# Experts stage: where the second half's routing stands in VectorE's and ScalarE's programs

**Profile.** One profiled execution on the slowest core, in us unless ns is written; L12 is line 12 of the kernel. 1 busy time (PEld: TensorE's weight loads), 2 busy tenths in 40 slices (PEclk: granted clock), 3 DMA queues, 4 the chain that ended last, 5 costly groups with the idle time before them and its releaser, 6 DMA issues. The chain is left out here.

```text
span 2302.5 us, 26545 instructions
## 1 busy us (share of the span) xinstructions
PE 1963.2 (85%) x9860; PEld 1428.3 (62%) x9860; DVE 1457.0 (63%) x3232; ACT 842.1 (37%) x1348; POOL 157.4 (7%) x147
## 2 busy tenths in 40 slices
PE   6988888798995888998989999899998974777786
PEld 4868777455553557586675866757577572455464
DVE  3667666223222577867778677776867764767666
ACT  2434434111111544344543535444354421333342
POOL 2011010100002000000000000000000002012010
PEclk8989899899996889999999999999999986777787
DMA  3000000500002120302102011030211102000000
GB/s 134 6 14 10 6 5 3 196 0 9 1 0 82 36 47 10 56 20 47 38 15 52 29 37 38 15 70 10 37 38 35 30 1 73 7 12 15 7 5 5
DMA packets 132528, 72.14 MB, mean 31 GB/s; under 512 B 109808, under 2 KB 122672, under 8 KB 131408
## 3 DMA queue, kind: packets, MB, share of 16 engines
q1 hardware_dynamic: 132400, 70.44, 11.8%
HBM read 57.13 MB, written 13.11 MB: 31 GB/s over the span
## 5 line engine op out<-in xcount | busy, mean ns | idle before, releaser
L1286 PE MATMUL c_bank<-c_Y,c_NP 128*128 128x128 f32 x1536 | 179.5, 277 | 20.9 <-ACT c_Y L1439 20.9
L1286 PEld LDWEIGHTS c_bank<-c_Y,c_NP 128*128 128x128 f32 x1536 | 174.9, 192 | 26.5 <-issue 26.5
L1604 DVE TENSOR_TENSOR c_Y<-c_V,c_bank 128x512 f32<-128x512 f32 x192 | 131.9, 687 | 85.9 <-PE c_bank L1286 85.9
L1542 DVE SCALAR_TENSOR_TENSOR c_cv<-c_pad,c_wcqk,c_cv 128x1024 f32<-128x1024 f32 x96 | 122.3, 1280 | 9.5 <-ACT c_cv L1416 8.7
L1210 PE MATMUL c_bank<-c_xT,c_wqk 128*128 128x512 f32 x256 | 118.5, 607 | 9.1 <-ACT c_zs L1435 5.5
L1542 DVE SCALAR_TENSOR_TENSOR c_cv<-c_pad,c_wcv,c_cv 128x1024 f32<-128x1024 f32 x96 | 122.5, 1283 | 4.9 <-ACT c_cv L1416 2.3
L1579 DVE SCALAR_TENSOR_TENSOR c_NP<-c_NP,c_cj,c_bank 128x256 f32<-128x256 f32 x256 | 104.8, 476 | 29.0 <-ACT c_NP L1445 29.0
L1278 PE MATMUL c_bank<-c_NP,c_Tb 128*128 128x256 f32 x512 | 122.1, 397 | 0.0
L1362 PE MATMUL c_bank<-c_wout,c_yT 128*128 128x256 f32 x512 | 121.7, 384 | 0.0
L1210 PE MATMUL c_bank<-c_xT,c_wv 128*128 128x512 f32 x256 | 111.9, 595 | 3.6 <-DVE c_acc L1632 3.6
L1167 POOL TENSOR_TENSOR c_V<-c_Y 128x512 f32<-128x512 f32 x32 | 39.9, 1247 | 1095.8 <-ACT c_Y L1439 1095.8
(11 more groups left out here) (406 smaller groups left out, 3922.3 us busy)
## 6 DMA issues: line engine op xcount, KB each, us to landing
b_wup<-b_in_wup SPq DMA_DIRECT2D x4, 1280.0 KB, 13.8
c_wqk<-c_in_wqk SPq DMA_DIRECT2D x9, 512.0 KB, 3.1
c_wv<-c_in_wv SPq DMA_DIRECT2D x8, 512.0 KB, 3.2
c_wz<-c_in_wz SPq DMA_DIRECT2D x8, 512.0 KB, 4.6
c_wout<-c_in_wout SPq DMA_DIRECT2D x8, 512.0 KB, 3.4
diagonal_blocks<-c_NP SPq DMA_DIRECT2D x64, 64.0 KB, 2.0
c_A<-diagonal_blocks SPq DMA_DIRECT2D x8, 512.0 KB, 3.6
c_NP<-no_blocks SPq DMA_DIRECT2D x32, 128.0 KB, 4.5
```

What stands on the lines that cost most here:

```text
L1286: last = pe.matmul(banks[n % 4][:, b * P:(b + 1) * P], lhsT(h, 4 * q + b), rhs(h, 4 * q + b), start=True, stop=True)
L1542: dve.scalar_tensor_tensor(cv[:, m % 2], pad[:, m % 2, :, t:t + S], w, cv[:, m % 2], ALU.mult, ALU.add)\
L1604: dve.tensor_tensor(rr(Y, h, q), rr(V, h, q), four(banks[n % 4][:, :]), ALU.subtract).then_inc(s["y_ready"], 1)
```

**Timings so far.**

| what | value |
|---|---|
| time, median of 3 runs | 2301.04 us (2299.54 to 2310.2) |
| the profiled execution: time, span | 2304.39 us, 2302.5 us |
| TensorE matmul busy | 1963.2 us (85%) |
| VectorE busy | 1457.0 us (63%) |
| ScalarE busy | 842.1 us (37%) |
| second half's routing on VectorE | 566.26 to 575.44 us |
| TensorE busy from 558 to 576 us | 10.13 us of 18.00 |
| mean granted TensorE clock | 0.905 |

**Computes.**

```python
def _L0_ffn_ref(hidden_states, w_gate, wg, wu, wd, sg, su, sd):
    ...
    logits = x @ w_gate.T
    probs = jax.nn.softmax(logits.astype(jnp.float32), axis=-1)
    top_w, top_i = jax.lax.top_k(probs, K)
    routing_weight = jnp.zeros((T, E), dtype=probs.dtype)
    routing_weight = routing_weight.at[jnp.arange(T)[:, None], top_i].add(top_w)
    g = jnp.einsum('th,ehi->tei', x, wg)
    u = jnp.einsum('th,ehi->tei', x, wu)
    act = jax.nn.silu(g) * u
    routed = jnp.einsum('te,tei,eih->th', routing_weight, act, wd)
    shared = jax.nn.silu(x @ sg) * (x @ su) @ sd
    ...
x = _layernorm(x + _L0_ffn_ref(x, ...), axis=-1)
```

**Modification.** VectorE's routing becomes a generator. For the first half it is run through at once. For the second half one step (one to two instructions) is issued behind each of the first half's chunks from chunk 3 on, thirteen in all. ScalarE's exponential for the second half is issued ahead of the first half's Silu of chunk 6. The two compares of a routing are now linked one after the other. Before the second half writes `parts`, VectorE waits for the first half's transposes.

```diff
+        NEXT_ROUTE = 3
...
-            for i in range(0, 2):
+            def exponentials(i):
+
                 act.wait_ge(s["route_step"], at(i, ROUTE, 2))
                 act.activation(prob[:, 0], prob[:, 0], ACT.Exp).then_inc(s["exp_ready"], 1)
+
+            for i in range(0, 2):
+                if i == 0:
+                    exponentials(0)
                 for t in range(ECH):
+                    if i == 0 and t == NEXT_ROUTE + 3:
+                        exponentials(1)
                     act.wait_ge(s["gate_ps"], at(i, ECH, t + 1))
...
-            for i in range(0, 2):
+            every = [P, HALF, EXPERTS, EXPERTS]
+
+            def route_half(i):
 
                 link = Linked(dve, s["route_step"], ROUTE, i)
                 mine = logits[:, bass.ds(i * HALF, HALF), :]
                 link(dve.tensor_reduce(col[:, 0, :], mine, AX.X, ALU.max))
+                yield
                 link(dve.tensor_tensor(prob[:, 0], mine, along(col[:, 0, :], EXPERTS), ALU.subtract))
+                yield
                 dve.wait_ge(s["exp_ready"], i + 1)
                 link(dve.tensor_reduce(col[:, 1, :], prob[:, 0], AX.X, ALU.add))
                 link(dve.reciprocal(col[:, 2, :], col[:, 1, :]))
+                yield
                 link(dve.tensor_tensor(prob[:, 1], prob[:, 0], along(col[:, 2, :], EXPERTS), ALU.mult))
-                every = [P, HALF, EXPERTS, EXPERTS]
+                yield
                 pj, pi = prob[:, 1].unsqueeze(2).broadcast_to(every), prob[:, 1].unsqueeze(3).broadcast_to(every)
-                link(dve.tensor_tensor(cmp_[:, 0], pj, pi, ALU.is_gt),
-                     dve.tensor_tensor(cmp_[:, 1], pj, pi, ALU.is_equal))
+                link(dve.tensor_tensor(cmp_[:, 0], pj, pi, ALU.is_gt))
+                yield
+                link(dve.tensor_tensor(cmp_[:, 1], pj, pi, ALU.is_equal))
+                yield
...
+                if i:
+                    dve.wait_ge(s["partsT_ps"], i)
                 link(dve.tensor_copy(parts[:, :, 0, :], route[:, 0]))
                 link(dve.tensor_tensor(route[:, 1], route[:, 0], parts[:, :, 0, :], ALU.subtract))
+                yield
...
                 dve.tensor_copy(parts[:, :, 2, :], route[:, 0]).then_inc(s["route_step"], 1)
+
+            for _ in route_half(0):
+                pass
+            for i in range(0, 2):
+                next_half = route_half(1) if i == 0 else iter(())
                 for n in range(ECH):
...
+                    if n >= NEXT_ROUTE:
+                        next(next_half, None)
+                for _ in next_half:
+                    pass
```

**Estimate beforehand.** TensorE was taken to set the time mid-half, except at the seam between halves. The wait's 7.87 us plus 3.17 us of clock gave 11.0, about 0.1 us against it, 10.9 net: 2290.0 us, range 2286.5 to 2293.5.

**Effect.** About level: a run takes 0.31% less time than it did.

| kernel | median | ratio to before, 95% interval |
|---|---|---|
| before | 2302.62 us (2298.74 to 2310.2, 14 runs) | |
| after | 2296.61 us (2288.31 to 2299.93, 14 runs) | 0.9969 (0.9957 to 0.9981) |

The change makes the kernel faster by 0.31%, which is 7.1 us of 2302.62 (4.4 to 9.9 us). By the plain medians it is 6.0 us. The forecast was a gain of 10.9 us and a time from 2286.5 to 2293.5 us, so the measured time lies above the range. The profiled execution of after took 2292.05 us with a span of 2290.1 us: it is one of the fastest of the 14, and reading its trace alone would make the change look too good.

What follows compares the result with a forecast made beforehand.

Steps and rivals of the forecast that it cites:

- 7.87 us go: Seam between the experts' halves: transposes follow chunk 1's matmuls at once, so TensorE's wait of 7.87 us for routing disappears.
- ScalarE doesn't hold them: At the seam: ScalarE's table load can be Silu's own, so two Silus finish before TensorE and the transposes needn't wait.
- The moved work should be hidden: Under the first half's chunks 3 to 15: routing steps, dearest 1.23 us, and the exponential's table loads fit idle VectorE and ScalarE.
- Gives back 7.91 - 4.74 = 3.17 us: Behind the seam, transposes to chunk 1's R matmul: with a short gap the clock stays at 2.4 GHz, saving 3.17 us.
- - 0.1: In the first half: the two compares no longer overlap, costing about 0.1 us against the gain.
- The start of the range: Whole kernel: the time before the change, from which the gain of 10.9 us led to the predicted 2290.0 us.

**Why the prediction was wrong.**

The main cause of the measured outcome is the one that was forecast: before, TensorE waited 7.87 us between the halves for VectorE's routing, and now it doesn't. A kernel that kept the hidden routing but made TensorE wait for a second one at the old place took 2305.29 us (ratio 1.0008 to before, against 0.9969 for the change), so the seam between the halves is worth 9.0 us. The direction was right; the size was not: 10.9 us were forecast and 7.1 measured (4.4 to 9.9). With the hidden steps moved to later chunks the ratio was 0.9968 (0.9958 to 0.9978), the same gain once more.

- "7.87 us go", the wait itself: right. In the trace of after no idle stands ahead of the transposes.
- "ScalarE doesn't hold them", the transposes: right. Both Silus end at 564.89 us, the transposes start at 565.31.
- "The moved work should be hidden": right as far as the traces show it. The first half took 153.8 us before, 153.9 with the routing under it, and 153.9 in a kernel without any second routing (its second half takes the first half's weights). That last kernel had a ratio of 0.9964, 1.2 us below after, which the intervals don't part from nothing.
- "Gives back 7.91 - 4.74 = 3.17 us", the time of the slow matmuls behind the gap: this is the step that failed. In the trace of after the matmuls there do run at the full clock, and the way from the transposes to the R matmul of chunk 1 takes 4.73 us. But the prediction put into the time of the whole kernel what one stretch of one trace showed, and the kernel got less. The kernel before with its gap filled by matmuls, which differs from before in this term alone, went the same way in 4.74 us in place of 7.91 and took 2303.71 us against 2304.34 for before on the same chip, a ratio of 1.0005 (0.9994 to 1.0017): a gain of 1.4 us at most. A pair of kernels with eight more gaps, idle in one and filled in the other, lay 14.7 us apart, 1.8 us a gap (1.4 to 2.2 by the scatter of the runs, an estimate). With 1.8 the sum is 7.87 + 1.8 - 0.1 = 9.6 us, inside the interval of the result at its far end; with nothing it is 7.8.
- The start of the range was off as well. It stood on one number for before, 2301.04 us of 3 runs; 14 runs gave 2302.62, so 1.6 of the 6.6 us between forecast and result are the start and not the gain. From 2302.62 the forecast gain would have given 2291.7 us, and 2296.61 were measured.

Why the kernel got back less than the trace showed stays open. It was not an unusual trace that misled: four traces hold the same wait, and 3.2, 1.6, 2.9 and 2.8 us were lost behind it. Nor does the kernel lose all of it elsewhere as a rule, as the pair with eight gaps shows, where the traces have 2.2 us a gap and the times 1.8. The stages around the experts differ from trace to trace by as much as is missing. Layer 0 attention, over before any changed instruction runs, took from 404.7 to 408.0 us. The delta rule took from 1181.7 to 1188.8 us in the four traces where TensorE stood idle between the halves and from 1186.9 to 1189.7 in the four where it didn't; one trace of each kernel doesn't separate that from chance.

The Trainium skill, "TensorE: Matmul & The Clock Gate", section "What's actually happening", says that the monitor behind the clock runs freely and doesn't start anew with a kernel, so that the point of the switch varies by 500 ns to either side. The traces agree that it varies, but the losses behind the same gap lie up to 1.6 us apart, and here the measurement decides. That a free-running monitor is the reason, no run here shows.

**What to carry to other kernels.**

Work that one engine does between two phases while TensorE waits is worth moving under the phase before if that phase leaves the engine idle enough for one step at a time. The pieces of idle needn't each be longer than a step: here a compare of 1.22 us went where VectorE had idled 0.93 us, and the wait of 2.93 us behind it took up the rest. Of the two terms of the gain, the wait came back about in full (7.87 us in the trace, 7.1 us in the measured time). Don't add the slow matmuls behind a gap to it from a trace: fill the gap with matmuls and time the whole kernel, or put in several gaps and fill them in a twin kernel. And where the forecast gain is a few tenths of a per cent, compare the untouched stages of the two traces first, above all those ahead of the change: if they differ by as much as the gain, the profiled pair says where the time goes but not how much.

**What the runs showed of the hardware.**

- The delta rule, which has the same instructions in every kernel here, took between 1181.7 and 1189.7 us in the eight profiled executions, with TensorE busy for 1048.09 and 1056.63 us in these two: 8 us in one stage, more than the change brings.
- An idle gap of 7.9 us on TensorE cost another 1.8 us behind it at the first of eight gaps and 2.4 us at the last (5.35 and 5.95 us to the next R matmul, against 3.54), and matmuls whose result nobody reads took that cost away: the whole kernel was 14.7 us shorter with the eight gaps filled. At the gap between the halves four traces lost 1.6 to 3.2 us, but filling that one gap alone brought the kernel 1.4 us at most.
- The loads of ScalarE's function table took 1.28 us each, for the exponential and for Silu, and one exponential of 0.26 us set among Silus brought two of them. The Trainium skill, "ScalarE activation tables: per-element evaluation and per-set limits", section "What a function is on this engine", names 1283 ns for such a switch, and the trace agrees.
